# First edge loop of a four-layer graph network: the embedding stage ahead of it becomes work inside it

## The chip, the cores and the metric

The kernel runs on one core of a Trainium2 chip. The metric is device time in microseconds (us) from launch to end; a lower number is better. The engines are PE (matmul, with its weight load PEld), DVE (vector), ACT (scalar), POOL (GpSimd, which here issues the indirect transfers) and SP (which here only issues transfers). Each engine runs its own program in order; they wait for each other through semaphores.

## What is computed

50,000 nodes with 48 features, 50,000 edges sorted by their target `dst`, and four graph layers, each followed by a layer norm of `x + layer(x)`.

```python
def _L0_gnn_ref(soft_label, e, src, dst):            # layer 0: attention over edges
    logits = e[:, 0]
    ex = jnp.exp(logits - segment_max(logits, dst)[dst])
    a = ex / segment_sum(ex, dst)[dst]
    return jax.nn.elu(segment_sum(soft_label[src] * a[:, None], dst))

def _L1_gnn_ref(h, edge_index, edge_attr, distances, atom_z, node_mult, ...):   # layer 1: gated convolution
    gate = silu(edge_attr @ W1.T + b1) @ W2.T + b2
    ei, ej = emb[atom_z[src]], emb[atom_z[dst]]
    gate = gate + jnp.sum(ei * (ej @ adaptW.T), axis=-1, keepdims=True)
    mj = node_mult[dst]
    msg = gate * h[dst] * (cw(distances) * mj)[:, None]
    ...
```

Layers 2 and 3 are two graph convolutions. `atom_z` is the node type, one of 119, and `emb` a table of 119 rows of 32. Layer 1 needs for each edge the embedding of the type of its source, and for each node the row `emb @ adaptW.T` of its own type and its multiplicity `node_vec`.

## The kernel before

Edges are worked on 128 at a time (one per partition); 392 such columns make 98 groups of Q = 4, two groups to a turn `it` of 49. `gat` has room for two groups.

**Preparation.** SP loads the edges' rows, some constants and all of x. PE turns rows into columns, DVE works out indices, flags and, by four scans over the edges, the softmax weights (alphas). SP stores the alphas and loads them back in another order.

**Embedding stage** (`load_z`, `store_z`, `emb_oh`, `emb_mm`, `emb_out`). In 49 blocks of 1,024 nodes SP loads the types, repeated over 119 partitions; DVE compares them with the partition's number (a one-hot); PE multiplies eight one-hots with the 119x64 table `EU` of both embeddings; ACT copies the results beside the block's rows of x; SP stores rows of 48 + 32 numbers to `tab0` and the node's own embedding and multiplicity to `tab1`.

**First edge loop** (98 groups n). POOL gathers four times 128 rows of `tab0` by `src` into `gat` (`gathers`, `free0`). ACT multiplies each gather by its alphas as it lands (L742), casts the group to bf16 (L746, the first part); DVE subtracts (L1437, `rest`), ACT casts the rest (L748, the second part), DVE subtracts again (L1451, the third part). Between its two subtractions DVE does, four times in turn, `combine0` of group n-2 (L1425, adds what PE summed to the accumulator `ACC`) and `onehot0` of group n+1 (L1416). PE's scatter matmuls (L981) multiply one-hots of the target with the three parts, over windows of 2, 3 or 4 blocks of 128 targets (`width`: 34, 34 and 30 groups), 12 matmuls per block of width. SP stores the embedding columns of each gathered group to `srcemb` and writes zeros to four tables for layer 1 (`side0`). PE, ACT and DVE have the groups written out one by one; the order on each engine is the order of the code:

```python
            for n in range(G):                       # PE, L971
                pe.wait_ge(s_oh, n * Q + Q)
                pe.wait_ge(s_par, n + 1)
                ...
                mm.then_inc(s_mm, 1)
```

`s_par` counts third parts, `s_hi` first parts, `s_mm` groups of scatter matmuls.

**After the loop** the node stage of layer 0 (L1504 on), layer 1's edge loop, and layers 2 and 3 follow.

Of the kernel before, what the change touches and what calls it, by code (L numbers as in the profile page):

```python
# [31 lines left out]
K0 = H + GE  # L32
# [99 lines left out]
def build(nc, x, src, dst, attr, ew, ew1, ntype, nvec, W1, b1, W2, b2, emb, adaptW, gamma, beta,  # L132
          L2W, L2b, L3W, L3b, L3g, L3be, out):
    ctx = ExitStack()
    with ctx:
# [10 lines left out]
        tab0 = dram("tab0", (P * T, K0))  # L146
# [7 lines left out]
        tab0v = tab0.rearrange("(p j) c -> p j c", p=P)  # L154
# [13 lines left out]
        gsrc = sb("gsrc", [P, T], I32)  # L168
        gdst = sb("gdst", [P, T], I32)
# [8 lines left out]
        pcol = sb("pcol", [P, 8])  # L178
        trash, halfpi, epsc, valid = (pcol[:, a:a + 1] for a in (0, 2, 3, 4))
# [26 lines left out]
        RI = ACC[:, 0:1024].bitcast(I32).rearrange("p (a b e) -> p a b e", a=2, b=4)  # L206
        RF = ACC[:, 1024:3584].rearrange("p (a b e) -> p a b e", a=5, b=4)
        zb = [ACC[0:NEL, 4096 + 1024 * s:5120 + 1024 * s].bitcast(I32) for s in range(2)]
        zoh = [ACC[0:NEL, 6144 + 1024 * s:7168 + 1024 * s] for s in range(2)]
        st0 = [ACC[:, 8192 + 640 * s:8832 + 640 * s].rearrange("p (t c) -> p t c", t=U) for s in range(2)]  # L210
        stu = [ACC[:, 9600 + 264 * s:9864 + 264 * s].rearrange("p (t c) -> p t c", t=U) for s in range(2)]


# [16 lines left out]
        def cut(n):  # L230
# [8 lines left out]
        oneh = sb("oneh", [P, SLOTS * Q, W * P], BF16)  # L239
# [4 lines left out]
        lrow = [cut(Q * P) for _ in range(2)]  # L244
        tmpc, tmpd, tmpi = drow[0][:, 0:T], drow[1][:, 0:T], lrow[0][:, 0:T].bitcast(I32)
# [3 lines left out]
        junk1 = cut(P)  # L249
        zero = cut(U * C1)  # L250
# [20 lines left out]
               for s in range(2)]  # L271
# [32 lines left out]
        r_go, r_zero, r_init, r_ld, r_use, r_pl, r_x, r_ix, r_st, r_q, r_bk, r_lm, r_ex, r_w, r_mm, r_df, r_dx, \  # L304
            r_new, r_sc, r_dv, r_mf, r_mx = (sem("r_" + n) for n in (
                "go", "zero", "init", "ld", "use", "pl", "x", "ix", "st", "q", "bk", "lm", "ex", "w", "mm", "df",
                "dx", "new", "sc", "dv", "mf", "mx"))
# [12 lines left out]
        s_zl = [sem(f"s_zl{s}") for s in range(2)]  # L320
        s_zo, s_zm, s_ze, s_zx = sem("s_zo"), sem("s_zm"), sem("s_ze"), sem("s_zx")
        s_zs = [sem(f"s_zs{s}") for s in range(2)]
# [60 lines left out]
        def _(sp):  # L383
# [18 lines left out]
            for a, arr in enumerate((dst, src, ew1.rearrange("e a -> (e a)"), ew, nvec)):  # L402
                to = RI[:, a] if a < 2 else RF[:, a]
# [23 lines left out]
            sp.dma_start(X[:, 0:FULL, :], x[0:FULL * P, :].rearrange("(j p) c -> p j c", p=P)).then_inc(s_x, 16)  # L427
            sp.dma_start(X[0:REST, FULL, :], x[FULL * P:N, :]).then_inc(s_x, 16)
# [16 lines left out]
            def load_z(m, s):  # L445
                n = min(U * P, N - U * P * (IT - 1)) if (not is_reg(m) and m == IT - 1) else U * P
                wait(sp, s_zo, m - 1)
                sp.dma_start(zb[s][:, 0:n], ntype[bass.ds(m * (U * P), n)].partition_broadcast(NEL)).then_inc(s_zl[s], 16)

            def store_z(m, s):  # L450
                sp.wait_ge(s_ze, m * 1 + 1)
                sp.wait_ge(s_zx, m * 1 + 1)
                sp.dma_start(tab0v[:, bass.ds(m * U, U), :], st0[s]).then_inc(s_zs[s], 16)
                sp.dma_start(tab1v[:, bass.ds(m * U, U), H:K1], stu[s]).then_inc(s_zs[s], 16)

            sp.wait_ge(s_pad, 2)
            load_z(0, 0)
            load_z(1, 1)
            with sp.Fori(0, IT // 2 - 1) as q:
                load_z(q * 2 + 2, 0)  # L460
                store_z(q * 2, 0)
                load_z(q * 2 + 3, 1)
                store_z(q * 2 + 1, 1)
            load_z(IT - 1, 0)
            store_z(IT - 3, 0)
            store_z(IT - 2, 1)
            store_z(IT - 1, 0)


            def side0(it):  # L470
                for g in range(2):
                    for k in range(Q):
                        sp.wait_ge(s_ga[g * Q + k], it * 16 + 16)
                    sp.dma_start(srcemb[:, bass.ds(it * (U * GE) + g * Q * GE, Q * GE)].rearrange("p (k c) -> p k c", k=Q),
                                 gat[:, g * Q:(g + 1) * Q, H:K0]).then_inc(s_vs[g], 16)
                for k in range(TABLES):
                    sp.dma_start(aggv[k][:, bass.ds(it * (U * C1), U * C1)], zero[:, :]).then_inc(s_zero, 16)

            sp.wait_ge(s_acz, 1)
            for k in range(TABLES):  # L480
                sp.dma_start(aggs[k][P * T:P * T + P, :], zero[:, 0:C1]).then_inc(s_zero, 16)
            with sp.Fori(0, IT) as it:
                side0(it)
# [79 lines left out]
        def _(pool):  # L563
# [19 lines left out]
            link(pool.iota(trash, [[1, 1]], base=P * T, channel_multiplier=1, allow_small_or_imprecise_dtypes=True))  # L583
            pool.memset(ones[:, :], 1.0).then_inc(s_const, 1)
# [9 lines left out]
            def residual(r, table):  # L594
# [3 lines left out]
                with pool.If(more > 0):  # L598
                    for g in range(2):
                        pool.wait_ge(s_vs[g], 16 * IT)  # L600
                    pool.wait_ge(r_go, r + 1)
                    pool.wait_ge(r_init, 16 * (NC + 1) * (r + 1))

                    def body(i):
                        n = i + T * r
                        wait(pool, r_sc, n * 16)
                        pool.tensor_copy(idx[:, 0, 0:1], gsrc[:, bass.ds(i, 1)]).then_inc(r_pl, 1)
# [28 lines left out]
            for it in range(IT):  # L636
                for g in range(2):
                    gathers(tab0, lambda k: gat[:, k, 0:K0], gsrc, it, g, lambda: free0(it, g))
# [3 lines left out]
            pool.wait_ge(s_t1, 16 * NC)  # L642
            pool.wait_ge(s_zero, 16 * TABLES * (IT + 1))
# [51 lines left out]
        def _(act):  # L695
# [5 lines left out]
            def emb_out(m, s):  # L701
                act.wait_ge(s_zm, m * 1 + 1)
                if is_reg(m) or m > 1:
                    act.wait_ge(s_zs[s], 16 * (m - s))
                ps = psum[:, s, :].rearrange("p (t c) -> p t c", c=2 * GE)
                act.copy(st0[s][:, :, H:K0], ps[:, :, 0:GE])
                act.copy(stu[s][:, :, 0:GE], ps[:, :, GE:2 * GE]).then_inc(s_ze, 1)
            act.wait_ge(s_nx2, 1)
            act.activation(expo, full, ACT.Exp).then_inc(s_nx3, 1)
            emb_out(0, 0)  # L710
            emb_out(1, 1)
            with act.Fori(1, IT // 2) as q:
                emb_out(q * 2, 0)
                emb_out(q * 2 + 1, 1)
# [1125 lines left out]
```

## Time and profile before

| | |
|---|---|
| timed runs | 4426.76 us median of 3 (4426.09 to 4430.85) |
| profiled execution | 4450.93 us, span 4449.2 us, mean granted clock of PE 0.789 |
| busy in the span | PE 1975.1 us, DVE 2327.6 us, ACT 826.4 us, POOL 2119.7 us |
| first gather of the first edge loop | 353.29 us |
| first instruction of the node stage that follows | 888.37 us |

Times inside the span are counted from its start. Busy time says how much an engine did; what a stage costs is read from what its engines waited for.

### The profile page before, as it was taken

The numbers are of one execution on the slowest core, as the hardware profiler recorded it, in microseconds if no ns is written. First come the engines' busy times: TensorE is split into PE (matmuls) and PEld (weight loads), VectorE is DVE, ScalarE is ACT, GpSimd is POOL, SyncE is SP. The second block draws the span as 40 slices with busy tenths as digits, with TensorE's granted clock in tenths as the row PEclk, the third lists the DMA queues.
The fourth block names the chain that finished last, engine by engine and source line by source line (L and its number), as shares of the span: only waits on it lengthen the run. The fifth ranks groups of instructions, "written<-read, shape, count | busy, mean of one in ns | idle before, by whom it ended". The sixth has DMA issues, their size and how long they took to land.

```text
span 4449.2 us, 60985 instructions
## 1 busy us (share of the span) xinstructions
PE 1975.1 (44%) x16447; PEld 1478.7 (33%) x16447; DVE 2327.6 (52%) x6829; ACT 826.4 (19%) x1849; POOL 2119.7 (48%) x1972
## 2 busy tenths in 40 slices
PE   2662233401555555555544442345656663345530
PEld 1662223301333333333322221234555552234310
DVE  4224445586333333333328998344567763445678
ACT  0112333354111111111112221000024340000021
POOL 0005777601888888888870001777710007777300
PEclk9999999999999999999997665555555555555665
DMA  6663444468333333333334331111100001111013
GB/s 143 181 181 103 120 126 124 119 46 60 55 54 52 55 54 54 54 52 54 55 50 148 140 140 61 30 30 30 30 25 34 37 37 31 30 30 30 15 31 55
DMA packets 477449, 306.23 MB, mean 69 GB/s; under 512 B 349791, under 2 KB 403413, under 8 KB 477340
## 3 DMA queue, kind: packets, MB, share of 16 engines
q1 hardware_dynamic: 370716, 233.60, 21.3%
q0 software_dynamic: 106624, 71.38, 12.6%
q8 instruction: 45, 0.74, 0.1%
q14 instruction: 64, 0.52, 0.0%
HBM read 176.66 MB, written 128.12 MB: 69 GB/s over the span
## 4 chain that ended last, share of the span: by engine, by line
DMA 26%; POOL 25%; issue 20%; DVE 17%; ACT 6%; PE 3%; SPq 1%; DVEq 1%; POOLq 0%; ACTq 0%
POOL A L591 16%; DMA A<-tab,gsrc 15%; POOL agg L662 8%; DMA agg<-ACC,idxs 7%; DMA ACC<-in_node_type_dram 3%; DVE A L1483 2%; DVE A L1486 2%; PE psum L947 1%; DVE A L1477 1%; DVE X L1494 1%; DVE A L1494 1%; ACT A L774 1%; PE psum L1113 1%; DVE A L1726 1%; DVE A L1709 1%
## 5 line engine op out<-in xcount | busy, mean ns | idle before, releaser
L591 POOL DMA_INDIRECT A<-tab,gsrc x1176 | 1120.0, 952 | 1589.6 <-DMA tab<-A 844.6
L662 POOL DMA_INDIRECT agg<-ACC,idxs x392 | 615.8, 1571 | 123.9 <-issue 108.3
L1065 PE MATMUL psum<-A,oneh 128*128 128x48 bf16 x6960 | 430.5, 213 | 296.0 <-DMA A<-tab,gsrc 249.2
L591 POOL DMA_INDIRECT A<-tab,gdst x392 | 381.7, 974 | 333.3 <-DMA tab<-X 214.1
L1670 DVE TENSOR_TENSOR ACC<-ACC,psum 128x98 f32 (+5 forms) x784 | 238.6, 304 | 432.6 <-PE psum L1065 346.8
L1065 PEld LDWEIGHTS psum<-A,oneh 128*128 128x128 bf16 x6960 | 343.8, 114 | 339.1 <-issue 199.5
L1018 PE MATMUL psum<-ACC 128*128 128x50 f32 x784 | 190.9, 421 | 488.7 <-DVEq L1585 488.7
L1018 PEld LDWEIGHTS psum<-ACC 128*128 128x128 f32 x784 | 174.6, 328 | 654.3 <-DVEq L1585 651.0
L981 PE MATMUL psum<-A,oneh 128*128 128x49 bf16 x3480 | 160.5, 218 | 376.1 <-DVE A L1451 376.1
L1062 PE MATMUL psum<-oneb,oneh 128*128 128x1 bf16 x1160 | 179.2, 174 | 307.4 <-DMA A<-tab,gsrc 216.3
L981 PEld LDWEIGHTS psum<-A,oneh 128*128 128x128 bf16 x3480 | 150.1, 119 | 386.5 <-DVE oneh L1416 382.6
L1575 DVE TENSOR_TENSOR ACC<-cols,A 128x4 f32<-128x4 f32 x98 | 16.2, 165 | 488.5 <-DMA A<-tab,gdst 488.5
L1659 DVE TENSOR_SCALAR oneh<-iota,relc 128x256 bf16<-128x256 f16 (+2 forms) x784 | 211.9, 338 | 107.1 <-DVE ACC L1670 103.8
L1046 PE MATMUL psum<-ACC,ident 128*128 128x350 f32 x448 | 167.6, 542 | 217.8 <-DMA ACC<-agg 217.8
L1062 PEld LDWEIGHTS psum<-oneb,oneh 128*128 128x128 bf16 x1160 | 132.8, 114 | 350.6 <-issue 175.1
L1085 PE MATMUL psum<-bd,oneh 97*128 97x96 f32 (+1 forms) x784 | 183.3, 428 | 107.5 <-ACT oneh L860 102.3
L1000 PE MATMUL psum<-ACC,wsm 40*48 40x512 f32 x196 | 187.1, 1057 | 74.3 <-ACT ACC L795 74.3
L947 PE MATMUL psum<-wsm,ACC 119*128 119x64 f32 x784 | 179.5, 424 | 90.0 <-DVE ACC L1273 89.1
L1085 PEld LDWEIGHTS psum<-bd,oneh 97*128 97x128 f32 (+1 forms) x784 | 171.1, 330 | 129.3 <-ACT oneh L860 123.6
L947 PEld LDWEIGHTS psum<-wsm,ACC 119*128 119x128 f32 x784 | 170.7, 330 | 98.6 <-DVE ACC L1273 55.4
L1046 PEld LDWEIGHTS psum<-ACC,ident 128*128 128x128 f32 x448 | 101.3, 230 | 283.7 <-issue 216.2
L995 PE MATMUL psum<-ident,ACC 128*40 128x128 f32 x392 | 100.0, 410 | 213.6 <-DMA A<-rows 207.9
(240 smaller groups left out, 3652.9 us busy)
## 6 DMA issues: line engine op xcount, KB each, us to landing
agg<-A SPq DMA_DIRECT2D x196, 200.0 KB
ACC<-agg SPq DMA_DIRECT2D x112, 350.0 KB, 5.2
A<-rows SPq DMA_DIRECT2D x98, 256.0 KB
ACC<-in_node_type_dram SPq DMA_DIRECT2D x48, 476.0 KB
A<-tab,gsrc POOLq DMA_INDIRECT x1176, 2.5
tab<-ACC SPq DMA_DIRECT2D x49, 320.0 KB, 4.3
tab<-A SPq DMA_DIRECT2D x28, 504.0 KB, 2.9
tab<-A SPq DMA_DIRECT2D x49, 288.0 KB, 2.0
```

The lines of the kernel that those rows point to most:

```text
L591: pool.indirect_dma_start(to(g * Q + k), None, table[:, :], bass.IndirectOffsetOnAxis(ap=index[:, i:i + 1], axis=0)).then_inc(s_ga[g * Q + ...
L662: pool.indirect_dma_start(aggs[k][:, :], bass.IndirectOffsetOnAxis(ap=idxs[:, g, k:k + 1], axis=0), osum[g][:, k, :], None, compute_op=ALU ...
L947: mm = pe.matmul(psum[:, s, k * 2 * GE:(k + 1) * 2 * GE], zoh[s][:, tile[k]], EU, start=True, stop=True)
L981: mm = pe.matmul(psum[:, 2 * g + k // 2, at:at + C0], oneh[:, (n % SLOTS) * Q + k, tile[w]], wpar[:, g * Q + k, b, 0:C0], start=b == 0, st ...
L1000: pe.matmul(psum[0:H, 2 + g, :], W1T, attT[g], start=True, stop=True).then_inc(s_hd, 1)
L1018: mm = pe.matmul(psum[:, 6 * (1 - h) + g, at:at + C1], eqm[g][:, k, :], msg[g][:, k, :], start=True, stop=True)
L1046: mm = pe.matmul(psum[:, 2 * s + h, 0:CH // 2 * C1], ident[:, :], aload[s][k][:, half], start=k == 0, stop=k == TABLES - 1)
L1062: pe.matmul(psum[:, 2 * g + k // 2, at + H:at + C0], oneh[:, g * Q + k, tile[w]], oneb[:, 0:1], start=True, stop=True)
L1065: mm = pe.matmul(psum[:, 2 * g + k // 2, at:at + H], oneh[:, g * Q + k, tile[w]], gatb[:, g * Q + k, b, :], start=b == 0, stop=b == PARTS - 1)
L1085: mm = pe.matmul(psum[:, bank, 2 * k * H:2 * (k + 1) * H], to[:, tile[k]], wgt, start=True, stop=True)
L1659: V.tensor_scalar(oneh[:, g * Q + k, 0:W * P], iota[:, 0:W * P], relc[:, bass.ds(i, 1)], None, ALU.is_equal).then_inc(s_oh2[layer], 1)
L1670: link(V.tensor_tensor(a, a, ps, ALU.add))
```

## The change

The first table `tab0` becomes the 50,000 rows of x as they are, in node order, with the node's type as a 49th column. The embedding stage goes. x is loaded from ACT's queue into a strided view `XN` of the buffer `X`, DVE writes the type column, SP stores it in four pieces and a tail of 848 rows; x itself is loaded again, block by block, by `side0`. In the edge loop the types of the four gathered columns (and, from the rows loaded at the start, of the nodes themselves) are spread over 119 partitions by PE (`spread`), compared there (on ACT as Relu(1 - Abs(z - p)) for edges, on DVE for nodes), and multiplied with three bf16 parts of the table by PE (`rows_of`); ACT copies the results out (`rows_z`, `rows_u`) and SP stores them to `srcemb` and `tab1`.

```diff
-K0 = H + GE
+K0 = H + 1
...
+            sp.dma_start(zi, ntype[0:P * JN].rearrange("(p j) -> p j", p=P)).then_inc(s_zi, 16)
+            sp.dma_start(zt, ntype[P * JN:N].rearrange("(p j) -> p j", p=TP)).then_inc(s_zi, 16)
...
-            sp.dma_start(X[:, 0:FULL, :], x[0:FULL * P, :].rearrange("(j p) c -> p j c", p=P)).then_inc(s_x, 16)
-            sp.dma_start(X[0:REST, FULL, :], x[FULL * P:N, :]).then_inc(s_x, 16)
...
+            sp.wait_ge(s_zx, 1)
+            sp.wait_ge(s_xn[4], 16)
+            sp.dma_start(tab0[P * JN:N, :].rearrange("(p j) c -> p j c", p=TP), xt).then_inc(s_tabt, 16)
+            for q in range(4):
+                sp.wait_ge(s_xn[q], 16)
+                js = slice(q * (JN // 4) * K0, (q + 1) * (JN // 4) * K0)
+                sp.dma_start(tabv[:, js], xnf[:, js]).then_inc(s_tab, 16)
             def side0(it):
+                js = slice(it * U, it * U + U)
+                if it < IT - 1:
+                    sp.dma_start(X[:, js, :], x[it * U * P:(it + 1) * U * P, :].rearrange("(j p) c -> p j c", p=P)).then_inc(s_x, 16)
+                else:
+                    sp.dma_start(X[:, it * U:FULL, :], x[it * U * P:FULL * P, :].rearrange("(j p) c -> p j c", p=P)).then_inc(s_x, 16)
+                    sp.dma_start(X[0:REST, FULL, :], x[FULL * P:N, :]).then_inc(s_x, 16)
+                for k in range(TABLES):
+                    sp.dma_start(aggv[k][:, it * (U * C1):(it + 1) * (U * C1)], zero[:, :]).then_inc(s_zero, 16)
...
+                    n = it * 2 + g
+                    sp.wait_ge(s_nv, n + 1)
+                    sp.dma_start(tab1v[:, n * Q:n * Q + Q, H:K1], stu[g]).then_inc(s_us[g], 16)
+                    sp.wait_ge(s_ev, n + 1)
+                    sp.dma_start(srcemb[:, n * (Q * GE):(n + 1) * (Q * GE)].rearrange("p (k c) -> p k c", k=Q),
+                                 est[g]).then_inc(s_vs[g], 16)
...
-            pool.wait_ge(s_zs[0], 32 * (IT // 2 + 1))
-            pool.wait_ge(s_zs[1], 32 * (IT // 2))
+            pool.wait_ge(s_tab, 16 * 4)
+            pool.wait_ge(s_tabt, 16)
...
-                    pool.wait_ge(s_vs[g], it * 16)
                     pool.wait_ge(s_v, n * Q - Q)
...
+            act.dma_start(xt[:, :, 0:H], x[P * JN:N, :].rearrange("(p j) c -> p j c", p=TP)).then_inc(s_xn[4], 16)
+            for q in range(4):
+                js = slice(q * (JN // 4), (q + 1) * (JN // 4))
+                act.dma_start(XN[:, js, 0:H], xn[:, js, :]).then_inc(s_xn[q], 16)
             act.wait_ge(s_nx2, 1)
...
+            def onehot_z(n):
+
+                act.wait_ge(s_zb, n + 1)
+                act.activation(zab, psum[0:NEL, 4, :], ACT.Abs, bias=npid, scale=1.0).then_inc(s_ab, 1)
+                act.wait_ge(s_ab, n + 1)
+                if n > 1:
+                    act.wait_ge(s_em, n - 1)
+                act.activation(zoh[0][n % 2], zab, ACT.Relu, bias=1.0, scale=-1.0).then_inc(s_zo, 1)
+
+            def rows_z(n):
+
+                act.wait_ge(s_em, n + 1)
+                if n > 1:
+                    act.wait_ge(s_vs[n % 2], n // 2 * 16)
+                act.copy(est[n % 2], psum[:, 6, 0:Q * GE].rearrange("p (k c) -> p k c", k=Q)).then_inc(s_ev, 1)
+
+            def rows_u(n):
+
+                act.wait_ge(s_nm, n + 1)
+                if n > 1:
+                    act.wait_ge(s_us[n % 2], n // 2 * 16)
+                act.copy(stu[n % 2][:, :, 0:GE], psum[:, 7, 0:Q * GE].rearrange("p (k c) -> p k c", k=Q))
+                act.copy(stu[n % 2][:, :, GE], mcol[:, n * Q:n * Q + Q]).then_inc(s_nv, 1)
+
+            for n in range(G + 2):
+                if n > 1:
+                    rows_z(n - 2)
+                if 0 < n <= G:
+                    rows_u(n - 1)
+                    onehot_z(n - 1)
+                if n >= G:
+                    continue
                 g = n % 2
                 rows, parts = wrow[:, g * Q:(g + 1) * Q, :], wpar[:, g * Q:(g + 1) * Q]
                 for k in range(g * Q, g * Q + Q):
                     act.wait_ge(s_ga[k], n // 2 * 16 + 16)
+                act.copy(zcol[:, 0, n * Q:n * Q + Q], gat[:, g * Q:g * Q + Q, H]).then_inc(s_zc, 1)
+                for k in range(g * Q, g * Q + Q):
                     act.mul(wrow[:, k, :], gat[:, k, 0:H], lcol[:, n // 2 * U + k:n // 2 * U + k + 1]).then_inc(s_v, 1)
...
+            def spread(to, a, n, done):
+
+                for k in range(Q):
+                    i = n * Q + k
+                    mm = pe.matmul(psum[0:NEL, to, tile[k]], zcol[:, a, i:i + 1].to_broadcast([P, NEL]), identb[:, :],
+                                   start=True, stop=True)
+                mm.then_inc(done, 1)
+
+            def rows_of(to, oh, a, done):
+
+                for k in range(Q):
+                    for b in range(PARTS):
+                        mm = pe.matmul(psum[:, to, k * GE:(k + 1) * GE], oh[:, tile[k]], embp[0:NEL, b, a * GE:(a + 1) * GE],
+                                       start=b == 0, stop=b == PARTS - 1)
+                mm.then_inc(done, 1)
+
+            pe.wait_ge(s_eb, 1)
+            for n in range(G + 2):
+                if n < G:
+                    if n:
+                        pe.wait_ge(s_no, n)
+                    spread(5, 1, n, s_nb)
+                if 0 < n <= G:
+                    pe.wait_ge(s_zc, n)
+                    if n > 1:
+                        pe.wait_ge(s_ab, n - 1)
+                    spread(4, 0, n - 1, s_zb)
+                    pe.wait_ge(s_no, n)
+                    if n > 1:
+                        pe.wait_ge(s_nv, n - 1)
+                    rows_of(7, zoh[1][(n - 1) % 2], 1, s_nm)
+                if n > 1:
+                    pe.wait_ge(s_zo, n - 1)
+                    if n > 2:
+                        pe.wait_ge(s_ev, n - 2)
+                    rows_of(6, zoh[0][n % 2], 0, s_em)
+                if n >= G:
+                    continue
                 g, w_ = n % 2, width(n)
                 pe.wait_ge(s_oh, n * Q + Q)
                 pe.wait_ge(s_par, n + 1)
...
+                    dve.wait_ge(s_nb, n + 1)
+                    if n > 1:
+                        dve.wait_ge(s_nm, n - 1)
+                    V.tensor_scalar(zoh[1][n % 2], psum[0:NEL, 5, :], pcol[0:NEL, 6:7], None, ALU.is_equal).then_inc(s_no, 1)
                     dve.wait_ge(s_mid, n + 1)
                     V.tensor_tensor(parts[:, :, 2, 0:H], rest, parts[:, :, 1, 0:H], ALU.subtract).then_inc(s_par, 1)
```

Not shown: the preparation gets a sixth transposed column (the nodes' types), a clamped index `gnat`, the type columns of `XN`, and four DVE operations that split the table into bf16 parts; `load_z`, `store_z`, `emb_oh`, `emb_mm` and `emb_out` and their loops are deleted, as is the old body of `side0`; the third slot of `onehot0` moves to another buffer; the clearing of `ACC` waits for the tail of the table instead of the embedding stage.

## Rows read from the trace of the kernel before

**Rows 1.** Stages: us, engines' busy time (x instructions), PE's clock, DMA share, GB/s.

```profile
200.00:250.00 50.00, 33.05 (x144) 31.38 (x144) 11.53 (x28) 5.83 (x18) 0.00 (x0) 1.00 0.66 181
...
353.30:888.40 535.10, 160.54 (x3480) 150.10 (x3480) 266.72 (x982) 190.41 (x589) 373.73 (x392) 1.00 0.45 119
```

**Rows 2.** Waits from 353 to 880 us: total us, times, longest.

```profile
POOL A L591 <- DMA tab<-ACC: 349.8, 1, 349.8
ACT A L742 <- DMA A<-tab,gsrc: 262.4, 253, 3.0
```

**Rows 3.** Timeline, preparation and first gathers: start, duration, instruction, [idle before].

```profile
28.93 45.04 SPq L428 DMA_DIRECT2D X<-in_x_dram  x1
31.96 0.24 PE L921 MATMUL psum<-ident,wsm 48*40 48x48 f32 x1 [31.96 <-DMA wsm<-in_L_gnn_beta_dram]
...
80.87 0.57 DVE L1263 TENSOR_TENSOR ACC<-ACC 128x392 f32<-128x392 f32 x1
...
84.22 0.66 SPq L448 DMA_DIRECT2D ACC<-in_node_type_dram  x2
...
353.29 1.10 POOL L591 DMA_INDIRECT A<-tab,gsrc  x1 [349.81 <-DMA tab<-ACC]
354.69 0.94 POOL L591 DMA_INDIRECT A<-tab,gsrc  x1 [0.30 <-issue]
```

**Rows 4.** Timeline of preparation: transposes of rows, and a column's copy.

```profile
34.36 5.24 PE L934 MATMUL psum<-ident,ACC 128*128 128x128 f32 x20
...
35.50 0.57 DVE L1192 COPY cols<-psum 128x392 f32<-128x392 f32 x1 [0.77 <-PE psum L934]
```

**Rows 5.** Stages again: the five microseconds with the fastest transfers.

```profile
2335.00:2340.00 5.00, 1.59 (x3) 1.10 (x4) 0.00 (x0) 0.00 (x0) 0.00 (x0) 1.00 1.03 376
```

**Rows 6.** Timeline of one group of width 4 in the first edge loop.

```profile
853.19 0.35 ACT L746 CAST A<-A 128x192 bf16<-128x192 f32 x1
...
853.64 0.36 DVE L1437 TENSOR_TENSOR A<-A 128x192 f32<-128x192 f32 x1 [2.84 <-ACT A L746]
...
856.04 0.35 DVE L1451 TENSOR_TENSOR A<-A 128x192 bf16<-128x192 f32 x1
...
856.50 2.16 PE L981 MATMUL psum<-A,oneh 128*128 128x49 bf16 x48 [3.44 <-DVE A L1451]
```

**Rows 7.** Timeline of groups of width 2 (448 us) and 3 (608 us).

```profile
448.14 0.34 ACT L742 ACTIVATE A<-A,cols 128x48 f32<-128x48 f32 x1 [2.71 <-DMA A<-tab,gsrc]
...
448.50 0.35 ACT L746 CAST A<-A 128x192 bf16<-128x192 f32 x1
...
449.61 0.79 ACT L742 ACTIVATE A<-A,cols 128x48 f32<-128x48 f32 x3
...
451.29 1.16 PE L981 MATMUL psum<-A,oneh 128*128 128x49 bf16 x24 [6.37 <-DVE A L1451]
...
608.51 0.35 ACT L746 CAST A<-A 128x192 bf16<-128x192 f32 x1
...
611.50 1.66 PE L981 MATMUL psum<-A,oneh 128*128 128x49 bf16 x36 [3.20 <-DVE A L1451]
```

**Rows 8.** Timeline of PE in the fourth layer's edge loop.

```profile
3999.78 0.55 PE L1065 MATMUL psum<-A,oneh 128*128 128x48 bf16 x9 [0.70 <-DMA A<-tab,gsrc]
```

**Rows 9.** Timeline of ACT in the embedding stage: two independent copies.

```profile
341.94 0.37 ACT L706 COPY ACC<-psum 128x256 f32<-128x256 f32 x1 [4.24 <-PE psum L947]
342.21 0.38 ACT L707 COPY ACC<-psum 128x256 f32<-128x256 f32 x1
```

**Rows 10.** Groups by line: busy us, mean ns of one, idle before.

```profile
L797 ACT ACTIVATE ACC<-psum,wsm 48x512 f32<-48x512 f32 x98 | 67.0, 684 | 203.3 <-PE psum L1000 203.3
...
L763 ACT ACT_TABLE_LOAD x14 | 18.0, 1283 | 0.9 <-issue 0.7
L777 ACT ACT_TABLE_LOAD x13 | 16.7, 1283 | 0.2
```

**Rows 11.** Timeline: the first instruction of the node stage.

```profile
888.37 0.93 DVE L1504 TENSOR_SCALAR A<-ACC 128x672 f32<-128x672 f32 x2 [1.61 <-issue]
```

More of the change, by code:

```diff
@@ L203, in build @@
         idxs = sb("idxs", [P, 2, Q], I32)
[L206 to L211, printed above, removed]
+        RI = ACC[:, 0:1536].bitcast(I32).rearrange("p (a b e) -> p a b e", a=3, b=4)
+        RF = ACC[:, 1536:4608].rearrange("p (a b e) -> p a b e", a=6, b=4)
+        XN = X[:, :, :].rearrange("p j c -> p (j c)").rearrange("p (j c) -> p j c", c=K0)
+        xt = ACC[0:TP, 8000:8392].rearrange("p (j c) -> p j c", c=K0)
+        zi = ACC[:, 8400:8784].bitcast(I32)
+        zt = ACC[0:TP, 8800:8808].bitcast(I32)
+        er = ACC[0:NEL, 8900:8964]
         SM = [ACC[:, 10240 + 400 * a:10640 + 400 * a] for a in range(14)]
@@ L249, in build, with hot @@
         junk1 = cut(P)
+        third = cut(Q * W * P // 2).bitcast(BF16).rearrange("p (k c) -> p k c", k=Q)
+        def hot(n, k):
+            return third[:, k] if n % SLOTS == 2 else oneh[:, (n % SLOTS) * Q + k]
         zero = cut(U * C1)
@@ L456, in _ @@
[L456 to L467, printed above, removed]
-            def side0(it):
-                for g in range(2):
[L472 to L477, printed above, removed]
+            tabv = tab0[0:P * JN, :].rearrange("(p j) c -> p (j c)", p=P)
@@ L479, in _ @@
             sp.wait_ge(s_acz, 1)
+            sp.wait_ge(s_xp, 1)
             for k in range(TABLES):
                 sp.dma_start(aggs[k][P * T:P * T + P, :], zero[:, 0:C1]).then_inc(s_zero, 16)
-            with sp.Fori(0, IT) as it:
+            for it in range(IT):
                 side0(it)
@@ L637, in _ @@
                 for g in range(2):
-                    gathers(tab0, lambda k: gat[:, k, 0:K0], gsrc, it, g, lambda: free0(it, g))
+                    gathers(tab0, lambda k: gat[:, k, 0:K0], gnat, it, g, lambda: free0(it, g))
             residual(0, tab0)
             pool.wait_ge(s_t1, 16 * NC)
+            for g in range(2):
+                pool.wait_ge(s_us[g], 16 * IT)
             pool.wait_ge(s_zero, 16 * TABLES * (IT + 1))
@@ L736, in _ @@
             act.wait_ge(s_acz, 1)
-            for n in range(G):
+            def onehot_z(n):
[24 more added lines that the diff above has]
+                    continue
                 g = n % 2
@@ L930, in _ @@
             pe.wait_ge(s_rowf, 1)
-            for a in range(5):
+            for a in range(6):
                 for b in range(4):
@@ L940, in _ @@
             pe.transpose(psum[0:1, 7, 0:P], flagr[:, :], ident[:, :]).then_inc(s_bb, 1)
-            def emb_mm(m, s):
-                pe.wait_ge(s_zo, m * 1 + 1)
-                wait(pe, s_ze, m - 1)
-                for k in range(U):
-                    mm = pe.matmul(psum[:, s, k * 2 * GE:(k + 1) * 2 * GE], zoh[s][:, tile[k]], EU, start=True, stop=True)
-                mm.then_inc(s_zm, 1)
             for k in range(4):
@@ L968, in _ @@
             t.then_inc(s_at0, 1)
-            for n in range(G):
+            def spread(to, a, n, done):
[32 more added lines that the diff above has]
+                    continue
                 g, w_ = n % 2, width(n)
@@ L1313, in link @@
                         dve.wait_ge(r_dv, mine.add(ins))
+                    if r == 0:
+                        for g in range(2):
+                            dve.wait_ge(s_vs[g], 16 * IT)
+                            dve.wait_ge(s_us[g], 16 * IT)
                     link(V.memset(rzero, 0.0))
```

140 lines of the change are left out of this document (60 added, 80 removed).

## The prediction

> **What bounds the kernel now.** I read the stages first, then the waits inside the first edge loop, then the instructions of single groups. The stage view shows two stretches that the change touches [rows 1]: an embedding stage in which the DMA engines are 0.66 busy and POOL does nothing, and the first edge loop, 353.3 to 888.4 us (535 us for 98 groups of four gathers), in which POOL's 392 gathers are busy for 374 us and PE for 161 us. The waits say who is late [rows 2]: POOL stood for 349.8 us until the last piece of the first table had landed, and ACT then waited 262 us of the loop for gathers. A gather is 0.94 us of work and 0.30 us of issue [rows 3], so four cost 4.96 us, and 535/98 = 5.46 us is what a group takes. POOL sets the loop; PE, DVE and ACT wait for it.
>
> In the loop of before, the engines stand well apart in time: DVE and ACT work on a group as its gathers land, and what PE does with group n is not needed by ACT before it writes the parts of group n+2.
>
> **Part 1, the stage that is removed.** POOL's first gather is at 353.29 us. What must come before it now: SP's list of small loads, the preparation on DVE, the store of the alphas, and then four stores of x with its type column, which SP issues behind the alphas. In before, PE started at 31.96 us, when the last small load had landed, DVE wrote the alphas at 80.87 to 81.44 us, and SP was through with them at 84.22 us [rows 3]. That is 49.5 us from PE's start to the alphas and 2.8 us for SP. DVE gets about 3.5 us more (one more transposed column, the index clamp, the type columns, four operations on the table of embeddings; 0.57 us is the price of one 392-column copy [rows 4]).
>
> Open is when PE starts, because x is now loaded from ACT's queue at the beginning, beside SP's list. The load of x held SP's queue for 45.04 us in before [rows 3]. If it doesn't disturb the list, PE starts at 32 us again; if the list stands behind all of it, at about 32 + 45 = 77 us. I take 50. The stores of 9.6 MB are between 26 us at the 376 GB/s of the heaviest stretch [rows 5] and 47 us at the rate at which x was loaded (9.6 MB in the 45 us just named, and the 2 us of a landing); they are long runs, so I take 28, and 2 us for landing. First gather: 50 + 49.5 + 3.5 + 2.8 + 28 + 2 + 1 = 137 us, with bounds 115 and 181. The table is ready 216 us earlier (172 to 238). DVE's clearing of ACC (16 us) lies under the stores.
>
> **Part 2, the loop.** POOL loses a wait (it no longer waits for the embedding rows to be stored) and reads fewer bytes; neither matters if another engine sets the pace, and one does. Follow three new waits through the program order:
>
> - ACT's turn n begins with the rows of groups n-2 and n-1 and the one-hot of n-1. All three wait for matmuls that PE issues at the head of its turn n.
> - PE's head of turn n stands in its program behind the scatter matmuls of group n-1, and these wait for the last part of group n-1.
> - DVE writes this part at the end of its turn n-1, behind the first subtraction, four pairs of combine and one-hot, and now a comparison as well; and that subtraction waits for the cast at the end of ACT's multiplications in turn n-1.
>
> So ACT n-1, DVE n-1, scatter matmuls of PE n-1, PE's head n and ACT n form a ring with nothing in it overlapped: a group costs the sum of four engines' work. The pieces:
>
> *ACT's cast to PE's first matmul.* At width 4 the cast starts at 853.19 us and PE at 856.50: 3.31 us, all of it DVE's subtraction, pairs and third part with their hops [rows 6]. At width 2 it is 448.50 to 451.29, 2.79 us; at width 3, 608.51 to 611.50, 2.99 us [rows 7].
>
> *DVE's added comparison*, 119x512 from PSUM. The nearest row copies 128x392 from PSUM in 0.57 us [rows 4], which scaled by columns is 0.74 us; an instruction that depends on nothing starts before the last one has ended, by about 0.1 us. I take 0.6; bounds 0.25 and 0.74.
>
> *Scatter matmuls*: 1.16, 1.66 and 2.16 us by width [rows 6, 7].
>
> *PE's head*: 8 spreading matmuls of 128 columns and 24 of 32 columns, bf16. Nine bf16 matmuls of 48 columns took 0.55 us, the last one's latency in it [rows 8], and 48 of 49 columns took 2.16 us [rows 6]: 0.045 us each, so 1.44 us, and I add 0.25 us for wider columns and seven waits: 1.7. Below, 1.4 us with nothing added; above, 0.26 us for each spreading one, as the fp32 transposes of 128 columns took (5.24 us for 20 [rows 4]): 3.2 us.
>
> *ACT's head and multiplications.* Two copies of 256 columns from PSUM follow each other by 0.27 us [rows 9]; of 128 columns 0.17 us, twice, and 0.09 us for the column of multiplicities. Abs over 119x512 from PSUM: 0.68 us is the 48x512 Silu [rows 10]; I take 0.62, and for the Relu, which waits for it, 0.03 + 0.55. The type column 0.10. Three multiplications span 0.79 us at 0.34 us each, so one follows another by 0.225 us, and the cast starts 0.36 us after the last one's start [rows 7]: 1.03 us. Sum 2.8 us from PE's end to the cast, 0.05 us for the hop in; bounds 2.45 and 3.6.
>
> The Trainium skill, "ScalarE: Activation LUTs", section "Table sets: the hidden batching unit", states that cheap functions such as relu, copy and abs stand in every table set. By that, Abs and Relu between multiplications load no table. The trace neither confirms nor denies it: the load after a square root stands at the Relu's own line [rows 10].
>
> Ring: 3.31 + 0.6 + 2.16 + 1.7 + 0.05 + 2.8 = 10.62 us at width 4; 9.80 at width 3; 9.10 at width 2. With 30, 34 and 34 groups: 318.6 + 333.2 + 309.4 = 961 us, and 951 us from the first cast to the last one. POOL needs 4.96 us of it and is hidden; so are SP's transfers, the reload of x among them, with some 19 us for each eight gathers and about ten issues.
>
> Averaged over the widths, with all bounds low the ring is 3.02 + 0.25 + 1.64 + 1.4 + 2.45 = 8.8 us, with all high 3.02 + 0.74 + 1.64 + 3.2 + 3.65 = 12.3 us. The change is even at this: from the first cast (145 us, see below) to 12 us before 888.4 there are 731 us for 97 turns, 7.5 us each. Already cast-to-PE and scatter matmuls alone, which before shows whole, average 4.7 us.
>
> **The sum.** First gather 137; four gathers and the landing 7.2; type column, multiplications, hop 1.1: first cast at 145.3. Last cast 145.3 + 951 = 1096. Then DVE without one-hots 2.9, scatter matmuls 2.2, and the tail of the embedding rows, which hangs on PE's head, ACT's head, PE's second rows, a copy and SP's store to its landing: 7.1. Node stage at about 1108 us; before it began at 888.37 [rows 11]. That is 219 us later. All that follows is unchanged, so the profiled execution of 4450.9 us would become 4670. Its 24 us over the median of the timed runs (4426.76) I leave as they are: 4646 us.
>
> **Rivals.**
>
> *The loop stays with POOL (faster).* If the ring didn't close, for instance because the head of PE's turn ran ahead of the scatter matmuls, the loop would keep its 535 us and only part 1 would count: 4427 - 216 = 4211 us. For it: POOL is the pace in before, and each engine's own added work fits in 5.46 us. Against: program order on PE and on ACT. It decides from a ring under 7.5 us, which is lower than my low bound. 6%.
>
> *Tables are loaded in the loop.* If Abs or Relu isn't in the set in which the multiplications run, each turn has two loads of 1.283 us [rows 10] in the ring: 98 x 2.57 = 251 us, 4897 us. For it: Relu carries its own 14 loads in the node stage. Against: there a square root had been loaded just before, and the Exp that follows loads nothing. 5%.
>
> *The front gives back less.* If SP's list stands behind x, PE starts at 77, the gathers at 164: 4673 us. This lies inside the range.
>
> *Gain and loss cancel* (within 0.2%, some 9 us): a ring of 7.4 to 7.6 us. 2%.
>
> **Chances and range.** The closed ring without table loads has 84%, the faster case 6%, even 2%, table loads 5%, something slower outside these 3%. For the ring, 0.8 us per turn either way is 78 us and the front 25 to 44 us: 4560 to 4750 holds about 8 in 10 of all cases. A change under 0.2% can't be told from none. Faster 0.06, same 0.02, slower 0.92.
>
> **What would show it.** Right: POOL's first gather near 137 us; in the loop POOL waits for ACT's multiplications, and its four gathers come each 9 to 11 us; ACT's row copies wait for PE, PE's scatter matmuls for DVE's third part, DVE's subtraction for ACT's cast, each once per group; the node stage starts near 1108 us. Wrong in size: pieces of a turn other than 2.8 (ACT), 3.4 to 3.9 (DVE), 1.7 (PE's head). Wrong in kind: four gathers in about 5 us, or ACT_TABLE_LOAD rows in the loop. The prediction would also fail if the fp32 matmuls of the later stages ran at another granted clock than before (1.00 in [rows 1, 5]); nothing here prices that.

## The result, and the profile after

| | before | changed |
|---|---|---|
| timed runs, median | 4426.43 us (4 runs, 4425.51 to 4430.85) | 4697.28 us (4 runs, 4696.48 to 4698.91) |
| ratio | | 1.061, 95% interval 1.0592 to 1.0629 |
| first gather of the first edge loop | 353.29 us | 163.99 us |
| node stage begins | 888.37 us | 1136.70 us |
| from there to the end of the span | 3560.8 us | 3558.0 us |

The change is slower by 6.1%, as forecast, and 51 us slower than the 4646 us forecast. The first gather comes 189 us earlier, but the loop that follows takes 973 us (163.99 to 1136.70) where it took 535, and all the rest is as long as it was in these two profiles (run 8 has another of the kernel before).

The stage view of the changed kernel answers to [rows 1]; its columns are the same, and the stretch is the loop from its first to its last cast:

```profile
172.40:1124.40 952.00, 308.12 (x6524) 300.61 (x6524) 312.04 (x1059) 334.38 (x1164) 363.55 (x386) 0.72 0.31 75
```

No engine is busy for even 0.4 of the loop, and yet nothing is idle by chance. The view of waits from 130 to 1150 us (answering to [rows 2]) says what each engine waited for:

```profile
PE psum L1040 <- DVE A L1508: 681.4, 98, 36.2
DVE A L1490 <- ACT A L782: 646.7, 98, 8.4
ACT A L754 <- PE psum L1005: 565.9, 98, 7.0
POOL A L602 <- ACT A L778: 483.2, 95, 6.4
...
POOL A L602 <- DMA tab<-X: 160.2, 1, 160.2
```

L1508 is the third part, L1490 the first subtraction, L782 the cast, L1005 the matmuls of `rows_of`, L754 the copy in `rows_z`, L778 the multiplications. Read from the top, PE waits for DVE, DVE for ACT, ACT for PE: a ring, each link 98 times, once per group. POOL, which set the pace before, hangs on it: 95 waits for the multiplications that free `gat`. In the kernel before, the same view (353 to 880 us) has this of POOL in the loop:

```profile
POOL A L591 <- issue: 89.8, 293, 0.7
...
POOL A L591 <- ACT A L742: 13.7, 24, 2.0
```

Its own issue was then the most of its waiting; now it waits 483.2 us for ACT, and every engine of the loop waits for another.

One turn of width 4, in order of time (start, duration, instruction, [idle before]), answers to [rows 6]:

```profile
1006.92 0.35 ACT L782 CAST A<-A 128x192 bf16<-128x192 f32 x1
...
1009.94 0.75 DVE L1506 TENSOR_SCALAR A<-psum,pcol 119x512 bf16<-119x512 f32 x1
1010.60 0.35 DVE L1508 TENSOR_TENSOR A<-A 128x192 bf16<-128x192 f32 x1
...
1011.05 2.16 PE L1040 MATMUL psum<-A 128*128 128x49 bf16 x48 [6.98 <-DVE A L1508]
...
1013.04 1.09 PE L997 MATMUL psum<-identb,zcol 128*119 128x128 bf16 x8
...
1013.91 0.85 PE L1005 MATMUL psum<-embp,A 119*128 119x32 bf16 x24
1014.80 0.27 ACT L754 COPY A<-psum 128x128 f32<-128x128 f32 x1 [6.68 <-PE psum L1005]
...
1015.22 0.70 ACT L743 ACTIVATE A<-psum,pcol 119x512 bf16<-119x512 f32 x1
...
1015.95 0.63 ACT L747 ACTIVATE A<-A 119x512 bf16<-119x512 bf16 x1
1016.48 0.18 ACT L776 CAST zcol<-A 128x4 bf16<-128x4 f32 x1
1016.57 1.00 ACT L778 ACTIVATE A<-A,cols 128x48 f32<-128x48 f32 x4
1017.61 0.35 ACT L782 CAST A<-A 128x192 bf16<-128x192 f32 x1
1017.84 0.94 POOL L602 DMA_INDIRECT A<-tab,gnat  x1 [6.00 <-ACT A L778]
```

From cast to cast it is 10.69 us. The pieces stand one behind another: ACT's cast at 1006.92 us, DVE's work until 1010.95, PE's from 1011.05 to 1014.76, and from 1014.80 ACT's again. Abs (L743) and Relu (L747) stand there with no ACT_TABLE_LOAD row between them and the multiplications, here or in any turn.

The front, SP's list of small loads in the changed kernel and what follows it (answering to [rows 3]):

```profile
2.17 52.05 ACTq L717 DMA_DIRECT2D X<-in_x_dram  x4
...
14.05 17.59 SPq L430 DMA_DIRECT2D ACC<-in_dst_dram  x1
...
33.31 17.63 SPq L432 DMA_DIRECT2D ACC<-in_dst_dram  x1
...
54.89 13.61 SPq L436 DMA_DIRECT2D ACC<-in_edge_weight_dram  x1
...
79.83 0.23 PE L957 MATMUL psum<-ident,wsm 48*40 48x48 f32 x1 [79.83 <-DMA wsm<-in_L_gnn_beta_dram]
...
132.58 0.35 SPq L456 DMA_DIRECT2D alpha<-ACC  x1
...
135.67 4.69 SPq L470 DMA_DIRECT2D tab<-X  x4
...
163.99 1.16 POOL L602 DMA_INDIRECT A<-tab,gnat  x1 [160.18 <-DMA tab<-X]
```

Three small loads hold SP for 48.8 us, and PE starts at 79.83 us instead of 31.96.

### The profile page after: what moved, and what is told of

It reads as the page before. It is cut to its first block, busy times and chain, and to the rows that moved or that the text cites. A ratio compares the mean times of both kernels' runs of the same rounds, so it can differ in the third digit from the quotient of the medians.

```text
span 4694.7 us, 65152 instructions
## 1 busy us (share of the span) xinstructions
PE 1943.9 (41%) x18803; PEld 1460.2 (31%) x18803; DVE 2341.5 (50%) x6786; ACT 942.4 (20%) x2339; POOL 2115.7 (45%) x1973
## 4 chain that ended last, share of the span: by engine, by line
DMA 21%; DVE 20%; POOL 20%; issue 16%; ACT 10%; PE 8%; DVEq 2%; SPq 2%; POOLq 0%; ACTq 0%
POOL A L602 13%; DMA agg<-ACC,idxs 10%; DMA A<-tab,gsrc 10%; POOL agg L674 6%; PE psum L1040 3%; DVE ACC L1478 2%; ACT A L778 2%; PE psum L997 2%; DVE A L1540 2%; DVE A L1543 1%; PE psum L1005 1%; ACT A L743 1%; DVE A L1534 1%; DVE X L1551 1%; DVE A L1551 1%
## 5 line engine op out<-in xcount | busy, mean ns | idle before, releaser
L602 POOL DMA_INDIRECT A<-tab,gsrc x784 | 742.5, 947 | 1091.4 <-DMA tab<-A 844.9
L602 POOL DMA_INDIRECT A<-tab,gnat x392 | 370.1, 944 | 734.1 <-ACT A L778 483.2
L1124 PEld LDWEIGHTS psum<-A,oneh 128*128 128x128 bf16 x6960 | 343.6, 114 | 337.6 <-issue 199.6
L1490 DVE TENSOR_TENSOR A<-A 128x192 f32<-128x192 f32 x98 | 35.1, 358 | 646.7 <-ACT A L782 646.7
L1040 PE MATMUL psum<-A,oneh 128*128 128x49 bf16 x2340 | 108.0, 218 | 469.2 <-DVE A L1508 469.2
L1040 PEld LDWEIGHTS psum<-A,oneh 128*128 128x128 bf16 x2340 | 101.0, 119 | 474.4 <-issue 321.0
L1067 PE MATMUL psum<-wsm,ACC 49*128 49x48 f32 x784 | 190.3, 415 | 0.8 <-ACT ACC L833 0.8
```

What stands on the lines that cost most here:

```text
L602: pool.indirect_dma_start(to(g * Q + k), None, table[:, :], bass.IndirectOffsetOnAxis(ap=index[:, i:i + 1], axis=0)).then_inc(s_ga[g * Q + ...
L1040: mm = pe.matmul(psum[:, 2 * g + k // 2, at:at + C0], hot(n, k)[:, tile[w]], wpar[:, g * Q + k, b, 0:C0], start=b == 0, stop=b == PARTS - 1)
L1067: mm = pe.matmul(psum[:, 4 + g, k * H:(k + 1) * H], hid[g][:, tile[k]], W2T, start=True, stop=True)
L1124: mm = pe.matmul(psum[:, 2 * g + k // 2, at:at + H], oneh[:, g * Q + k, tile[w]], gatb[:, g * Q + k, b, :], start=b == 0, stop=b == PARTS - 1)
```

## The experiments

Runs 1, 2, 3 and 5 were made in one sitting, 4, 6 and 8 in a second, 7 and 9 in a third; each ratio is to runs of the kernel before in the same sitting.

**1. ACT's embedding work one turn later.** The ring closes because ACT's turn n begins with what PE does at the head of its turn n. Here ACT takes the rows and the one-hot of one group earlier, with PE and DVE as in the changed kernel.

```diff
-            for n in range(G + 2):
-                if n > 1:
-                    rows_z(n - 2)
-                if 0 < n <= G:
-                    rows_u(n - 1)
-                    onehot_z(n - 1)
+            for n in range(G + 3):
+                if n > 2:
+                    rows_z(n - 3)
+                if 1 < n <= G + 1:
+                    rows_u(n - 2)
+                    onehot_z(n - 2)
```

> The changed kernel with one edit: on ACT the rows and one-hots of each group are taken one turn later (rows of n-3 and n-2, one-hot of n-2, where it was n-2, n-1 and n-1). All work is kept. Ring theory: ACT's turn n now needs only PE's head of turn n-1, which stands before the scatter matmuls of n-1, so the ring closes over two turns and about 10.6 us are shared by two groups; the loop falls to POOL's pace of 5.0 to 5.5 us a group, some 430 us less: 4697 - 430 = 4265 us. Rival, the added work on ACT and PE is what costs, in whatever order: ACT and PE have as much to do as before this edit, so 4650 to 4700 us.

Measured: 4247.73 us (4 runs, 4246.43 to 4252.69), ratio 0.9595 (0.9579 to 0.9611). 450 us less than the changed kernel, with the same instructions. First cast 173.7 us, node stage 690.3 us: 517 us for the loop, 5.3 us a group. The waits from 160 to 690 us:

```profile
PE psum L1040 <- DVE A L1508: 248.4, 79, 37.4
...
DVE A L1490 <- ACT A L782: 170.7, 88, 8.2
...
POOL A L602 <- issue: 91.4, 299, 0.6
...
ACT A L754 <- PE psum L1005: 71.9, 48, 4.3
```

ACT's wait for PE is down from 565.9 us to 71.9 and POOL's for ACT's multiplications is not among these lines (20.0 us, 27 times); what POOL mostly waits for is its own issue. POOL sets the pace again, at least in the narrow groups. At width 4 a group takes 5.31 us (527.62 to 681.55 us for 29 turns), and there the expectation's other term, a ring over two turns of 10.69 / 2 = 5.35 us, is not told apart from POOL.

Nor did a faster PE do it. In the first 34 groups the 24 scatter matmuls take 1.16 us each time, as they do in the changed kernel, and yet a group takes 5.21 us (176.29 to 348.27 us for 33 turns) where it took 9.06 (174.97 to 473.99). So the ring, and not the amount of work, made the loop long, and the rival, in which the added work costs wherever it stands, falls.

**2. The load of x behind the small loads.** ACT waits until SP's list has landed before it loads x.

```diff
+            act.wait_ge(s_w, 16 * 16)
             act.dma_start(xt[:, :, 0:H], ...
```

> The changed kernel with one edit: ACT issues the load of x only when SP's small loads have landed (it waits for the last of them). Theory: beside x, SP's list took until about 80 us instead of 32; alone it is through at about 34, x lands at about 86, the alphas are there at about 88, the first gather comes at about 120 instead of 164 us: 44 us less, 4653 us. Rival, the list is slow by itself (five loads more, single pieces on few engines): PE still starts near 80 us, x comes later still, and the time rises by 30 to 50 us.

Measured: 4659.25 us (4658.31 to 4660.84), ratio 1.0525 (1.0508 to 1.0543): 38 us less than the changed kernel. PE started at 33.50 us and the first gather came at 125.68. PE's start, the first gather, and the same three small loads as above, now without x beside them:

```profile
33.50 0.24 PE L958 MATMUL psum<-ident,wsm 48*40 48x48 f32 x1 [33.50 <-DMA wsm<-in_L_gnn_beta_dram]
...
125.68 1.15 POOL L602 DMA_INDIRECT A<-tab,gnat  x1 [121.86 <-DMA tab<-X]
```

```profile
10.25 2.44 SPq L430 DMA_DIRECT2D ACC<-in_dst_dram  x1
...
13.03 6.70 SPq L432 DMA_DIRECT2D ACC<-in_dst_dram  x1
...
20.38 2.48 SPq L436 DMA_DIRECT2D ACC<-in_edge_weight_dram  x1
```

11.6 us instead of 48.8. The list is not slow by itself; x beside it makes it so. What is full shows in the stage view from 14 to 32 us, of the changed kernel and then of this run: the DMA engines' share (last number but one) is 1.00 against 0.12.

```profile
14.00:32.00 18.00, 0.00 (x0) 0.00 (x0) 1.10 (x2) 0.00 (x0) 0.00 (x0) 1.00 1.00 189
```

```profile
14.00:32.00 18.00, 0.00 (x0) 0.00 (x0) 0.00 (x0) 0.00 (x0) 0.00 (x0) 1.00 0.12 29
```

PE started 46 us earlier, but the run gave back only 38: ACT now issues x until 76.7 us, and its Exp, which DVE needs for the alphas, stands behind that in ACT's program. DVE waits 7.1 us for it.

**3. PE's 12 small matmuls of the nodes' rows issued twice.** Nothing else is changed.

```diff
...
-                    rows_of(7, zoh[1][(n - 1) % 2], 1, s_nm)
+                    rows_of(7, zoh[1][(n - 1) % 2], 1, None)
+                    rows_of(7, zoh[1][(n - 1) % 2], 1, s_nm)
```

> The changed kernel with the twelve matmuls of the nodes' rows issued twice in each of PE's heads (same operands, same result). Ring theory: everything in the ring counts in full; twelve of these matmuls take 0.42 us (24 take 0.85 us), 98 times is 41 us more: 4738 us. Rival, PE has slack and the loop is set by ACT or by transfers: no change, 4697 us.

Measured: 4729.13 us (4727.64 to 4729.55), ratio 1.0683 (1.0665 to 1.0701), 32 us more. The group of small matmuls now reads:

```profile
1018.61 1.17 PE L1005 MATMUL psum<-embp,A 119*128 119x32 bf16 x36
```

1.17 us instead of 0.85, and 98 turns of 0.32 us are 31 us: PE, busy for a third of the loop, has no slack in it at all. 12 of them cost 0.32 us, not the 0.42 that I had put.

**4. The same doubling with the ring open** (the edits of 1 and 3 together).

> ACT's rows and one-hots one turn later, as in the run that did this alone, and PE's 12 small matmuls of the nodes' rows issued twice, as in the run that did that alone. The doubled matmuls cost 32 us where the ring was closed, 0.32 us a turn. Ring theory: with the ring open PE has some 2 us to spare in each turn of 5.3 us, and the same matmuls cost nothing: 4248 us, within 5 of it, and rows of x36 where there were x24. Rival, added work costs wherever PE stands in the chain, because DVE's third part and PE still follow each other: 4248 + 32 = 4280 us.

Measured: 4253.55 us (4250.71 to 4254.88), ratio 0.9609 (0.9593 to 0.9625), beside 0.9595 (0.9579 to 0.9611) for run 1: at most some us, where 32 were paid in the ring. The 12 matmuls are there (3528 in the loop instead of 2352) and are hidden. In the two profiles the node stage begins at 690.48 us here and at 690.30 in run 1. The expectation's bound of 5 us was passed by less than one; whether a few of these us are real the intervals don't tell.

**5. Both cures together** (the edits of 1 and 2).

> Both edits, the later rows on ACT and the later load of x. If ring and front are independent the two gains add: 4697 - 430 - 44 = 4220 us, about 205 us under the kernel before. Rival, once the loop is fast something else of the front sets its start (the clearing of ACC, the alphas): up to 20 us less gain.

Measured: 4209.68 us (4207.85 to 4213.43), ratio 0.9511 (0.9495 to 0.9527): 4.9% faster than the kernel before, so the idea of the change pays once neither of its two side effects is there. The gains of runs 1 and 2 add up: 449.6 + 38.0 = 487.6 us, and 487.6 were measured, so ring and front are independent. First gather 125.3 us, node stage 649.8 us.

**6. x on SP's queue, the table's stores ahead of the alphas.** On top of the open ring, to shorten the front further.

```diff
+            sp.dma_start(xt[:, :, 0:H], x[P * JN:N, :].rearrange("(p j) c -> p j c", p=TP)).then_inc(s_xn[4], 16)
+            for q in range(4):
+                js = slice(q * (JN // 4), (q + 1) * (JN // 4))
+                sp.dma_start(XN[:, js, 0:H], xn[:, js, :]).then_inc(s_xn[q], 16)
             sp.wait_ge(s_cp, 1)
...
+            sp.wait_ge(s_zx, 1)
...
+                sp.dma_start(tabv[:, js], xnf[:, js]).then_inc(s_tab, 16)
             sp.wait_ge(s_nw, 1)
             sp.dma_start(alpha_d.rearrange("(p e) -> p e", p=P), full).then_inc(s_ad, 16)
...
```

> The loop with the open ring, and another front: x is loaded from SP's queue behind the list of small loads (its place in the kernel before), and the four stores of the first table are issued ahead of the store of the alphas. The best front so far loaded x from ACT's queue behind the list: there PE started at 33.4 us, ACT's Exp had to wait until x was issued and DVE for it (7 us), the alphas came at 92 us, the stores were issued at 95.7 and the first gather was at 125.3. Front theory: x is issued by 75 us and landed soon after, the stores go out at about 76 to 81 and are done 28 us later, first gather at about 107; the alphas, whose store now stands behind the table's in SP's queue, let the first cast follow at about 118 instead of 133.6: 4209.7 - 15.5 = 4194 us. Rival: the front is worth less, because the alphas come through SP's queue so late that the first cast waits for them as long as before: 4210 us.

Measured: 4216.34 us (4214.00 to 4220.69), ratio 0.9530 (0.9514 to 0.9546): not 4194, and no better than run 5. SP's list and what hung on it:

```profile
30.28 43.37 SPq L450 DMA_DIRECT2D X<-in_x_dram  x4
73.69 12.46 SPq L452 DMA_DIRECT2D bd<-bd  x1
...
88.51 4.85 SPq L468 DMA_DIRECT2D tab<-X  x4
93.40 1.25 SPq L470 DMA_DIRECT2D alpha<-ACC  x1
116.31 0.38 SPq L473 DMA_DIRECT2D ACC<-alpha  x1
...
124.58 16.23 DVE L1346 MEMSET ACC<- 128x19404 f32 x1 [4.11 <-issue]
...
140.90 0.20 ACT L776 CAST zcol<-A 128x4 bf16<-128x4 f32 x1 [53.16 <-DVEq L1347]
```

The first gather came at 116.65 us, 9 us earlier than in run 5, but a small transfer behind x was 12.46 us in being issued, the alphas, stored behind the table, could be loaded back only at 116.31 us, and DVE, which clears ACC only after them, laid its 16.23 us bare: ACT's first piece of work began at 140.90 us and the first cast at 142.03, after 133.55 in run 5. That the clearing was covered by the stores was in my own sum for the prediction, and I had forgotten it in this expectation.

**7. x on SP's queue behind the edges' rows, the alphas ahead of the table again.**

```diff
...
+                sp.dma_start(XN[:, js, 0:H], xn[:, js, :]).then_inc(s_xn[q], 16)
             sp.wait_ge(s_nw, 1)
             sp.dma_start(alpha_d.rearrange("(p e) -> p e", p=P), full).then_inc(s_ad, 16)
...
                 sp.dma_start(tabv[:, js], xnf[:, js]).then_inc(s_tab, 16)
```

> The open ring again, with x on SP's queue, but now behind the small loads and the edges' rows, and with the alphas' store ahead of the table's stores as in the changed kernel. In the run before this one the alphas stood behind the table's stores and x's load in SP's queue: they came back at 117 us, and DVE's clearing of ACC (16 us) with them, and the first cast was later than it had been. Theory: what a front costs is the order of SP's queue. ACT's Exp is no longer held by the issue of x (7 us of DVE's wait), the alphas are stored at about 85 to 88 us, x is issued by 38 + 43 = 81 us and landed soon after, so that the table's stores go out at about 89 to 94 instead of 95.7 to 100.6: first gather at about 119 instead of 125.3, and 4209.7 - 6 = 4204 us. Rival: the transfers of x and of the table share the same rings so that the stores land no earlier: first gather 125, 4210 us.

Measured: 4216.80 us (4214.26 to 4218.69) where the kernel before took 4438.28 in that sitting: ratio 0.9497 (0.9479 to 0.9516), which overlaps run 5's. The front in the profile:

```profile
39.10 42.05 SPq L459 DMA_DIRECT2D X<-in_x_dram  x4
86.53 7.00 SPq L461 DMA_DIRECT2D alpha<-ACC  x1
```

The alphas' store, behind x, took 7.00 us to issue, the table's stores went out at 97.56 us and the first gather came at 125.86: the forecast of 119 failed, and what came is the rival's front, the same by another way. That the stores land no earlier because they share rings with x, as the rival has it, is not shown. x's load kept its queue for 42 to 45 us in all these runs, whoever issued it (45.04 in the kernel before, 52.05 beside SP's list in the changed kernel), and what was behind it waited.

**8. The kernel before, profiled again.**

> The kernel before, once more, for its profiled execution. In the first profile it took 4450.9 us, where its timed runs have a median of 4427 to 4428. If a profiled execution of this kernel is always some 24 us longer, it is about 4450 again, and a difference of two profiled executions can't be carried onto the median of the timed runs. If the first was a stray one, it is about 4428 now.

Measured: 4427.08 us, span 4425.3. The first profile was a stray execution, some 24 us longer than the others. First gather at 345.24 us (353.29 in the first), node stage at 875.45 (888.37), and 3549.8 us from there to the end (3560.8): a little everywhere.

**9. The changed kernel, profiled again.**

> The changed kernel once more, for its profiled execution: whether PE's start at 80 us and the first gather at 164 us are its own or belong to one execution. If the load of x beside SP's list sets them, they are within 3 us of these; and the stretch after the start of the node stage is 3558 us again, against 3550 in the second profile of the kernel before and 3561 in the first.

Measured: 4702.65 us, first gather 164.12 us, first and last cast 172.4 and 1124.5, node stage 1137.1: the front and the loop are the kernel's own, to within a microsecond. From the node stage to the end it took 3563.8 us, not 3558.0: that stretch differs by 6 us between two executions of this kernel, and by 11 between the two of the kernel before.

## Why the prediction was right, and where it was off

**The ring** held as described, link by link, and in size: from the first cast to the last one I forecast 951 us and 952.0 were measured (172.4 to 1124.4). Its pieces at width 4: cast to PE 4.13 us (forecast 3.31 + 0.6 = 3.91), scatter matmuls and PE's head with the hop 3.75 us (2.16 + 1.7 + 0.05 = 3.91), ACT 2.81 us (2.8); the sum is 10.69 us against 10.62. The first two were off by 0.2 us in opposite directions, so part of this fit is luck; the narrower groups fit as well (9.83 us against 9.80 at width 3, 9.06 against 9.10 at width 2). DVE's comparison takes 0.75 us and its slot is 0.66, near the value scaled from the copy of [rows 4]; PE's head takes 1.6 us, near the rate of [rows 6], and not the 3.2 us of the upper bound. Run 1 shows that the ring is the cause, and runs 3 and 4 that any work in it counts in full and the same work outside of it does not.

**The rival in which the loop stays with POOL** failed where I said that it would, on program order. Run 1 shows how near it was: shift one engine's share by a group, and the loop and its tail take 517 us from the first cast. The deciding quantity was how many groups lie between the engines, and not how busy any of them is. *That gain and loss cancel* needed turns of 7.5 us; 952.0 us for 97 turns is 9.8.

**No tables are loaded in the loop.** Abs, Relu, copies and multiplications follow each other in all 98 turns without one. The Trainium skill, "ScalarE: Activation LUTs", section "Table sets: the hidden batching unit", states that cheap functions, relu, copy and abs among them, stand in every table set. The trace agrees, with no load between 172.4 and 1124.4 us.

**What failed: "I take 50".** The front was forecast at 137 us for the first gather and came at 164. The step that failed is the size put on PE's start: 79.8 us, just over the upper bound of 77, instead of 50. I had bounded it by x standing ahead of SP's list. What happened was worse by a little and different in kind: SP's loads of a row into one partition or of a column of four-byte pieces, issued while x was being moved, were themselves slowed: three of them held SP for 48.8 us, and for 11.6 without x (run 2). The rest of the front came as worked out: from PE's start until DVE had written the alphas 52.8 us (49.5 + 3.5 = 53.0), from there to the first gather 31.4 (2.8 + 28 + 2 + 1 = 33.8). The case that I had named as the rival "the front gives back less", with 164 us for the first gather, is the one that came. The forecast's lower bound of 115 us for the first gather leaves the 2 us of landing out; with them it adds up to 117.

The Trainium skill, "DMA: Bandwidth & Descriptors", section "Issuing engines are not separate DMA queues", states that transfers of all issuing engines run on the same 16 DMA engines and interleave, and that a second issuer saves only the time of issue. The trace agrees with the first: beside x the 16 engines were full (share 1.00, run 2). The price here was on the other issuer: ACT's queue took x off SP, and SP's list ended 46 us later.

**And the base.** I carried a difference of positions (219 us) from the profiled execution onto the median, with its 24 us left as they were. Run 8 shows that they were not a constant: 13 us of them lay ahead of the node stage (888.4 against 875.5), in the stretch that the change replaces, and 11 us behind it. The miss of 51 us is so made up of 27 us for the front, 2 us for loop and tail (1136.7 - 1124.4 = 12.3 where I had 12, the loop 952.0 where I had 951), 13 us of the stray execution in the replaced stretch, and 8 us by which the stretch behind the node stage was longer than in run 8 (3558.0 against 3549.8). That makes 50. The 8 us I had put at nothing, and what they are stays open. In part they are no chance: from the first gather by `dst` in layer 1 to the last, the changed kernel and all its variants take 1225.1 to 1226.4 us, and the kernel before 1222.5 and 1220.7.

**Left open.** I did not try to put DVE's or PE's share a turn later instead of ACT's, nor to shorten the front by making the small loads fewer; which of the three shifts is cheapest is not shown.

## What to carry to other kernels

Work that fits into every engine's idle time may still not fit into the loop: write down, for each engine, which group's result it needs at which place of its turn (its work on one group), and follow these needs round. If the walk comes back to the engine one turn earlier with no group in between, the turn costs the sum of all the pieces; one group of distance at one place (run 1, six changed lines, 450 us) takes it away.

A large load that is moved to another queue may not be out of the way: here it slowed the small loads of the first queue (48.8 us for three, instead of 11.6), and what stood behind it on its new one waited (the Exp of run 2, the store of 7.00 us in run 7). Before a difference of profiled positions is put on a median, look at whether the profiled execution has the median's time; if not, its surplus may lie in the very stretch that goes.

## What was not expected of the hardware

In layer 1's loop the changed kernel shows a granted clock of 0.50 (the lower level, 1.2 GHz) where the kernel before shows 1.00 (2.4 GHz), and takes 1222.5 us instead of 1219.3, 0.3% more. Stage view of the changed kernel, then of the kernel before, over the same work:

```profile
1344.60:2567.10 1222.50, 653.03 (x2137) 412.42 (x2136) 419.75 (x2037) 169.41 (x388) 985.03 (x773) 0.50 0.35 53
```

```profile
1096.60:2315.90 1219.30, 652.30 (x2136) 412.10 (x2135) 419.79 (x2038) 169.79 (x388) 981.64 (x773) 1.00 0.39 54
```

Groups by line, the fp32 matmuls of 128x50 in the changed kernel and before (busy us, mean ns):

```profile
L1077 PE MATMUL psum<-ACC 128*128 128x50 f32 x784 | 190.8, 421 | 490.0 <-DVEq L1643 490.0
```

```profile
L1018 PE MATMUL psum<-ACC 128*128 128x50 f32 x784 | 190.9, 421 | 488.7 <-DVEq L1585 488.7
```

421 ns under both records. So the worry at the end of the prediction, that the fp32 matmuls of these stages would run at another clock, had no object. These rows alone don't tell whether the record is wrong or this shape doesn't depend on the clock. The bf16 matmuls of the first edge loop do. In the changed kernel the record falls from 0.99 to 0.50 between these two stretches, and 68 matmuls of the same shapes keep PE busy for 3.21 us in each:

```profile
490.00:500.00 10.00, 3.21 (x68) 3.13 (x68) 3.33 (x13) 3.45 (x12) 4.19 (x5) 0.99 0.38 93
...
510.00:520.00 10.00, 3.21 (x68) 3.13 (x68) 3.39 (x13) 3.62 (x13) 3.94 (x5) 0.50 0.33 75
```

In run 1 a change of level is visible in durations: windows over two sets of 48 scatter matmuls 5 us apart,

```profile
564.80:567.00 2.20, 2.14 (x50) 2.17 (x51) 1.38 (x6) 1.04 (x4) 1.79 (x2) 0.53 1.08 342
569.50:570.90 1.40, 1.37 (x51) 1.40 (x52) 0.00 (x0) 1.37 (x6) 0.95 (x1) 1.00 0.70 136
```

PE was busy throughout both, for 2.14 us at 0.53 and for 1.37 us at 1.00. The 24 matmuls of [rows 7] took 1.16 us, which is the slower of these rates, though the record of before says 1.00 there: the level shown for its first edge loop is not borne out by its durations. In these traces a granted clock of 1.00 is to be trusted only where the durations of one shape agree with it.
